# Mixing weights of a Fourier layer: sums in eight pieces from chunk 8 on, and six of them centred on GpSimd after the last Newton chain

**Profile.** One profiled execution on the slowest core, in us unless ns is written; L12 is line 12 of the kernel. 1 busy time (PEld: TensorE's weight loads), 2 busy tenths in 40 slices (PEclk: granted clock), 3 DMA queues, 4 the chain that ended last, 5 costly groups with the idle time before them and its releaser, 6 DMA issues. The chain is left out here.

```text
span 1000.2 us, 19734 instructions; the slowest of 8 cores (988.5 to 1000.2 us)
## 1 busy us (share of the span) xinstructions
PE 860.2 (86%) x7991; PEld 665.0 (66%) x7991; DVE 515.7 (52%) x1118; ACT 484.9 (48%) x763; POOL 276.3 (28%) x203
## 2 busy tenths in 40 slices
PE   4898999999999899999999998998899981945546
PEld 3475879979979788988888988997222220532334
DVE  4755456856546756646846645746010112465425
ACT  0753645644645454654654653535688860331101
POOL 1601005734305643503753503516000005000010
PEclk9999999999999999999999999989899995967558
DMA  5004006004006104005104004300000001000000
GB/s 153 12 2 96 1 2 190 1 2 96 1 2 156 36 1 96 1 2 128 64 2 88 10 2 109 129 1 1 1 1 6 1 1 27 1 0 1 0 0 6
DMA packets 30249, 35.75 MB, mean 36 GB/s; under 512 B 27280, under 2 KB 27536, under 8 KB 28240
## 3 DMA queue, kind: packets, MB, share of 16 engines
q1 hardware_dynamic: 29708, 34.04, 13.2%
q0 software_dynamic: 384, 0.39, 0.1%
q10 hardware_dynamic: 68, 0.07, 0.0%
HBM read 24.66 MB, written 9.83 MB: 34 GB/s over the span
## 5 line engine op out<-in xcount | busy, mean ns | idle before, releaser
L839 ACT ACTIVATE h<-tp,consts 128x512 f32<-128x512 f32 x160 | 137.6, 867 | 80.3 <-PE tp L430 79.2
L864 POOL TENSOR_TENSOR rstd<-var,mhalf 128x16 f32<-128x16 f32 x48 | 139.8, 2913 | 6.4
L799 DVE TENSOR_REDUCE ssum<-sq 128x16 f32<-128x512 f32 x128 | 86.6, 682 | 61.1 <-ACT sq L828 60.9
L828 ACT ACTIVATE sq<-main 128x512 f32<-128x512 f32 x96 | 57.4, 598 | 105.2 <-PE main L420 93.1
L381 PE MATMUL aux<-consts,yd 96*96 96x128 f32 x512 | 102.0, 343 | 6.1 <-DVE zq L619 4.2
L420 PEld LDWEIGHTS main<-convw,h 128*128 128x128 f32 x768 | 103.5, 196 | 5.4
L430 PE MATMUL tp<-consts,xn 128*128 128x128 f32 x640 | 97.5, 276 | 10.6 <-ACT h L839 3.7
L420 PE MATMUL main<-convw,h 128*128 128x128 f32 x768 | 103.7, 279 | 0.0
L417 PE MATMUL main<-zq,consts 96*128 96x256 f32 x384 | 101.5, 387 | 0.7 <-issue 0.7
L381 PEld LDWEIGHTS aux<-consts,yd 96*96 96x96 f32 x512 | 95.1, 270 | 9.2 <-DVE zq L619 5.2
L688 POOL TENSOR_SCALAR t_w<-t_w 128x1152 f32<-128x1152 f32 x8 | 25.0, 3126 | 263.7 <-DVE t_w L619 263.7
(11 more groups left out here) (265 smaller groups left out, 1519.1 us busy)
## 6 DMA issues: line engine op xcount, KB each, us to landing
mixw<-in_tok_mix SPq DMA_DIRECT2D x4, 2304.0 KB, 13.7
y_scratch<-t_w SPq DMA_DIRECT2D x64, 144.0 KB, 3.2
yd<-y_scratch SPq DMA_DIRECT2D x8, 1152.0 KB, 7.7
mixw<-in_block_consts SPq DMA_DIRECT2D x1, 3441.5 KB, 17.9
yd<-in_x SPq DMA_DIRECT2D x2, 384.0 KB, 3.4
consts<-in_tok_consts SPq DMA_DIRECT2D x1, 552.5 KB, 5.3
xs<-in_tok_raw SPq DMA_DIRECT2D x1, 368.5 KB, 3.6
gat<-tok,rows POOLq DMA_INDIRECT x12, 2.3
```

The lines of the kernel that those rows point to most:

```text
L799: dve.tensor_reduce(ssum[:, c % 4, :], sq[:, c % 2, :].rearrange("p (n c) -> p n c", c=CH), AX.X, ALU.add).then_inc(red_done, 1)
L828: act.activation(sq[:, c % 2, :], wide[c % 6][:, :], ACT.Square, scale=CH ** -0.5 / (CUBIC if c % 4 >= 2 or c < 2 else 1)).then_inc(sq_ful ...
L839: act.activation(out, in_, fn, bias=gb[:, 1, stage:stage + 1] if l is None else gb[:, 1, bass.ds(stage, 1)], scale=gb[:, 0, stage:stage + ...
L864: pool.tensor_tensor(rstd[:, c % 4, :], var[:, c % 4, :], mhalf[:, :], ALU.pow).then_inc(rstd_done, 2)
```

**Old kernel.**

- time, median of 3: 996.31 us
- profiled execution: its own time / span of its slowest core: 1002.04 us / 1000.2 us
- spans of the cores: 988.5 to 1000.2 us
- granted TensorE clock, mean of the cores: 0.930 to 0.939
- busy: TensorE, VectorE, ScalarE, GpSimd: 86%, 52%, 48%, 28%
- one weight sum on VectorE (16 in all): 1344 ns
- one centring on GpSimd: scale, subtract, negate, copy: 297, 2127, about 1650, about 660 ns
- fetch of a layer's weights, issue to landing: 13.7 us median

**Computes.**

```python
for i in range(LAYERS):                                   # 4 layers, 32 channels, 12 x 12 modes
    x_ft = jnp.fft.rfft2(h)
    out_ft[:, :, :M1, :M2]  = einsum('bixy,ioxy->boxy', x_ft[:, :, :M1, :M2],  w1r[i] + 1j * w1i[i])
    out_ft[:, :, -M1:, :M2] = einsum('bixy,ioxy->boxy', x_ft[:, :, -M1:, :M2], w2r[i] + 1j * w2i[i])
    x1 = jnp.fft.irfft2(out_ft, s=(h, w))
    x2 = einsum('bchw,oc->bohw', h, conv_w[i]) + conv_b[i]
    h = layer_norm(x1 + x2, ln_g[i], ln_b[i])             # over the 32 channels
    if i < LAYERS - 1:
        h = gelu(h)
```

**Patch.** The sums are cut into eight pieces of half the size. In the main stage of unit 0 VectorE sums pieces 0 to 5 at chunks 8 to 13 and pieces 6 and 7 behind its last copy of the stage. GpSimd centres pieces 0 and 1 between its power for chunk 9 and that for chunk 12, then waits for the end of the last Newton chain and centres the other six. The first layer's weights, prepared in the embedding stage, are cut in eight as well, one sum behind each of chunks 2 to 9. The fetch of the weights stays as it was.

```diff
-MIX_PARTS = 4
+MIX_PARTS = 8
 
 MIX_COLS = M1 // 4 * 2 * 2 * CH
-MIX_AT = 10
+MIX_AT = 8
+MIX_FIRST, MIX_MAIN = 2, 6
...
-                if l is not None and u == 0 and MIX_AT <= c < MIX_AT + MIX_PARTS:
+                if l is not None and u == 0 and MIX_AT <= c < MIX_AT + MIX_MAIN:
                     dve_mixsum(dve, l + 1, c - MIX_AT)
             for d in range(NCH - 2, NCH):
                 scale(d)
...
             if nxt is not None:
                 drain_inverse(dve, 0, *nxt, 6)
+            if l is not None and u == 0:
+                for k in range(MIX_MAIN, MIX_PARTS):
+                    dve_mixsum(dve, l + 1, k)
...
                     pool.tensor_tensor(rstd[:, c % 4, :], var[:, c % 4, :], mhalf[:, :], ALU.pow).then_inc(rstd_done, 2)
+                if c == 9 and l is not None and u == 0:
+                    for k in range(MIX_FIRST):
+                        pool_mix(pool, l + 1, k)
             if l is not None and u == 0:
-                for k in range(MIX_PARTS):
+
+                pool.wait_ge(newton, (q + NCH) * NEWTON_OPS)
+                for k in range(MIX_FIRST, MIX_PARTS):
                     pool_mix(pool, l + 1, k)
```

**Outcome.** The edit cost 0.69% of the run time.

The change is slower: 1004.63 us (median of 6) against 996.89 us for the kernel before on the same chip, ratio 1.0069, 95% interval 1.0049 to 1.0090, so about 6.9 us. The forecast was 999.1 us with a range up to 1003.5, 2.8 us above the 996.31 of before: right in sign, and too small.

The account below looks back on a forecast made before the run. TensorE was taken to bound these stages, VectorE mattering only where it hands over late. Terms +1.8 + 2.9 + 1.5 - 3.4 gave +2.8 us, so 999.1 us, 8 times in 10 between 994.5 and 1003.5.

Parts of the forecast that it names:

- The fetch stays, so VectorE will sit some 4.5 us in the third stage and 7.8 in the second.: Sums from chunk 8: VectorE waits for weights, so TensorE gets scaled chunks late, +1.8 us third stage, +2.9 us second.
- In the first stage the weights land early enough to cost nothing.: First of the three stages: the unmoved fetch lands early enough that the earlier sums cost nothing.
- A long stall is followed by slow matmuls, say 1.5 us.: TensorE after a longer stall and a new one: matmuls below full clock cost 0 to 3 us, say +1.5 us.
- The tail gives back 3.4 us.: Stage ends: with GpSimd held until the last Newton chain ends, TensorE's waits for late VectorE copies go, -3.4 us.

**Why the prediction was too low.**

**The main cause of the slowdown is the start of the weight sums at chunk 8: VectorE, which works in program order, sits there waiting for a fetch that was not moved, and TensorE runs dry behind it.** With all pieces centred behind the last chain, the start at chunk 8 took 1.0021 of the time before and the start at chunk 10 took 0.9910: 11 us from that one number, with an uncertainty of some 2.4. Taking the wait away at chunk 8 by an earlier fetch points the same way: 0.9929 for the whole change against 1.0069, 14 us, of which 3 are what the earlier fetch gives in the kernel before too (0.9970).

Point by point, as the prediction had it:

- *The fetch stays, so VectorE will sit some 4.5 us in the third stage and 7.8 in the second.* Right in kind and near in size: 4.97 and 6.70 us on the slowest core, and TensorE stalled 2.06 and 3.80 us, where 1.8 and 5.0 were forecast. In both stages about 2.9 us of the wait were hidden by VectorE's lead over TensorE.
- *In the first stage the weights land early enough to cost nothing.* Wrong: there too VectorE waited (5.08 us on that core), and TensorE stalled 0.86 to 2.17 us on every core. The kernel before began its first sum there at 175.73 without a wait, which says only that the weights had landed by then; the sum at chunk 8 stands some 4 us earlier, and in the kernel after it began at 175.93 (VectorE's timeline before, then after):

```profile
175.73 1.34 DVE L926 TENSOR_REDUCE mixsum<-mixw 128x36 f32<-128x1152 f32 x1
```

```profile
175.93 0.75 DVE L935 TENSOR_REDUCE mixsum<-mixw 128x18 f32<-128x576 f32 x1 [5.08 <-DMA mixw<-in_tok_mix]
```

- *A long stall is followed by slow matmuls, say 1.5 us.* Right in kind. After the stall of 3.80 us the granted clock averaged 0.53 of full speed for the next 6 us, close to the lower of the two levels (1.2 and 2.4 GHz), and the matmul groups took 1.92 us for 1.03. That stage lasted 60.45 us, 6.7 more than the 53.7 that it takes without such stalls, of which the stall itself is 3.8 and the lower clock 2.8 (0.47 of 6 us). Stalls of about 2 us were followed by slow groups on some cores only. Per core and over the three stages, the clock below full speed took 3.0 us of TensorE's busy time after and 0.9 before: +2.2 for the 1.5 of the sum.
- *The tail gives back 3.4 us.* Right in what it removes: the stretched step of the last chain and the waits for the inverse banks vanished on every core. The size was off both ways. Holding GpSimd alone in the kernel before gave 1.0 us of time (interval -0.4 to 2.5); with the halved sums, and with weights that are there in time in both kernels, the whole change of cut and order is worth 7.1 us (0.9970 to 0.9899). The sum had missed a second wait there: before, TensorE waited 2.3 us per core at the first inverse matmuls, which by the code need chunk 11 scaled. That wait stayed when GpSimd alone was held (2.8 us) and went with the halved sums, which stand for a shorter time ahead of that scale.
- **The step that failed: the sum has no term for the two pieces that GpSimd now centres between its powers.** The prediction had read that GpSimd's subtraction stretches a Newton chain, and applied it to the last chain only; the two early pieces do the same to the chain of chunk 11. In the kernel after that chain took 4.65 us where 2.55 was measured without them, and TensorE stalled about 2.0 us behind it in 17 of the 24 stages of the eight cores. Leaving these two pieces to the end brought the time from 1.0069 to 1.0021: 4.8 us, where the distance between the 2.8 us forecast and the 6.9 measured is 4.1.

Added up from TensorE's timeline in the three stages, as the mean of the eight cores, the change against before is:

| | measured, us | forecast, us |
|---|---|---|
| stalls behind the late weights | +5.1 | +4.7 (1.8 + 2.9) |
| lower clock | +2.2 | +1.5 |
| waits at the inverse matmuls | -4.9 | -3.4 |
| stalls behind chunk 11's chain | +4.6 | no term |
| together | +7.0 of the 7.1 by which these stages grew | +2.8 |

The missing term alone is as large as the miss. That the other three terms together came out near the forecast is luck: their errors, +0.4, +0.7 and -1.5, nearly cancel. So is the close +5.1, of which 1.5 fall in the first stage, put at nothing, and about 3.5 in the other two, put at 4.7.

By the measured times, with the fetch late throughout, the parts of the change are: the finer cut with all centring behind the last chain and sums from chunk 10, -9.0 us; the start at chunk 8, +11.1; the two pieces beside chunk 11's chain, +4.8. They add up to the 6.9 by construction, and their sizes depend on the order: with the weights in time the two pieces cost 3.0 us (0.9899 to 0.9929), as VectorE's lead over TensorE then hides part of the stretched chain (a stall of 0.62 us instead of 2.0).

The stretch itself, in the kernel after: a VectorE step that began at 491.32 ended at 492.51, and GpSimd's subtraction ran from 491.30 to 492.46; the step ended only when the subtraction was over. The Trainium skill, "SBUF — State Buffer", section "Who interferes with whom", says that a VectorE instruction with two SBUF inputs, or in a two-port mode, contends with a GpSimd instruction that reads SBUF, and that the later one blocks fully. The trace agrees for the subtraction: 1.19 us for a step that is 0.19 otherwise. The section also names copies and `tensor_scalar` as able to enter a two-port mode; the chain's first step, a `tensor_scalar` with a single tensor input, took 0.83 us beside the subtraction instead of 0.17.

The late fetch costs 12.2 us of time with all centring at the end (0.9899 to 1.0021, uncertain by some 2.4). On TensorE's timeline the three stages show 9.2 us per core of it (171.3 against 162.1 us): 5.9 are stalls for scaled chunks (4.1 to 7.7 on the cores), 1.9 the clock below full speed (0 to 3.4), and 1.4 were not assigned. What stays open is why the time moves more than the mean core. The slowest core sets the time, and with the late fetch the three cores on which these stages are longest (173.0 to 174.2 us together) are also the three with the longest spans; but this was not separated from noise.

**What to carry to other kernels.**

Before a consumer is moved forward, read what it waits for in the trace, and move the producer with it: an engine that works in program order turns an early wait into a wait of everything behind it, and the stall is then priced by what it exceeds the engine's lead, about 2.9 us here. When one overlap has been found harmful (GpSimd's subtraction beside a chain of small VectorE steps), look for every other place where the change makes the same pair meet. Where the slowest core sets the time, look at all cores and not at the mean: holding GpSimd alone took 3.2 us off the mean core's stages and 1.0 off the time, the early fetch alone 2.4 and 3.0, a difference at the edge of noise.

**What the runs showed of the hardware that was not expected.**

Not everything that GpSimd does stretches VectorE. Its power over 16 columns reads two SBUF operands and lasts 2.92 us, and the first steps of the last chain run beside it at their usual length; the first of them is the step that took 0.83 us beside the subtraction (kernel after, GpSimd's and then VectorE's timeline):

```profile
498.31 2.92 POOL L868 TENSOR_TENSOR rstd<-var,mhalf 128x16 f32<-128x16 f32 x1
```

```profile
499.97 0.17 DVE L697 TENSOR_SCALAR var<-ssum 128x32 f32<-128x32 f32 x1
500.28 0.18 DVE L700 TENSOR_SCALAR rstd<-var 128x32 int32<-128x32 int32 x1
500.56 0.19 DVE L702 TENSOR_TENSOR newton_w<-rstd 128x32 f32<-128x32 f32 x1
```

On all eight cores no step of a chain that began beside such a power, from about 0.3 us after its start on, took over 0.20 us. Nor did the sums over the weights (0.74 to 0.75 us each, one input) grow beside GpSimd: those beside its subtraction took 0.74. The Trainium skill, "SBUF — State Buffer", section "SBUF: two separate sides", has the lock held for the whole instruction; beside the power the measurement shows none of that, and it decides here.
